# A graph network: blocks of edges shared out anew between TensorE and GpSimd in the edge layer

### What is the reference?

```python
x = _layernorm(x + _L0_gnn_ref(x, src, dst, L0_gnn_W, L0_gnn_b))
x = _layernorm(x + _L1_gnn_ref(x, edge_weight, src, dst))
x = _layernorm(x + _L2_gnn_ref(x, edge_weight1, src, dst, W1, b1, W2, b2))
x = _layernorm(x + _L3_gnn_ref(x, edge_index, ...))
...
def _L2_gnn_ref(h, e, src, dst, W1, b1, W2, b2):
    x = concatenate([h[src], h[dst], e], axis=1)        # per edge
    m = relu(x @ W1 + b1) @ W2 + b2
    return segment_sum(m, dst, num_segments=h.shape[0])
```

### What does the change do?

Groups 3 and 7 give four blocks to PE and one to POOL, so PE has 32 blocks (30 before) and POOL 18 (20 before). The edge layer's loop counts steps of 25 segments (64, six to a usual group and eight to groups 3 and 7) apart from POOL's chunks (54); `CHUNK_AT` says which chunk, if any, a step takes along. The sorts beside L1's dense blocks go by a table of slots, `SORT_AT`: a slot is one dense block, 100 in both passes; the first twenty sorts come every third slot, the other twelve every third or fourth. The loops of SyncE, GpSimd, ScalarE, TensorE and VectorE follow those tables in the same way; those of TensorE are shown, with VectorE's and SyncE's of the edge layer. ScalarE's sums, GpSimd's sort values, VectorE's sorts and the counts of the histogram (`MOST` in place of `PEG`) are left out here.

```diff
@@ -75,13 +75,13 @@
     assert SLICES * SLICE == AROW and SLICES < GPB
     assert GROUPS % 2 == 0 and JI * GPB % 3 == 0 and JI % 2 == 0 and BPB % 2 == 0 and NPP > 2 * JI
 
-    PEG = 3
-    POG = GT - PEG
-    PE_BLOCKS = [g * GT + POG + i for g in range(GROUPS) for i in range(PEG)]
-    POOL_BLOCKS = [g * GT + i for g in range(GROUPS) for i in range(POG)]
+    PEG = [4 if g in (3, 7) else 3 for g in range(GROUPS)]
+    POG = [GT - n for n in PEG]
+    MOST = max(PEG)
+    PE_BLOCKS = [g * GT + POG[g] + i for g in range(GROUPS) for i in range(PEG[g])]
+    POOL_BLOCKS = [g * GT + i for g in range(GROUPS) for i in range(POG[g])]
     NPE, NPO = len(PE_BLOCKS), len(POOL_BLOCKS)
     CPB = TILES // CHUNK
-    CPG = POG * CPB
     NCH = NPO * CPB
     MSGS = 4
     SLOTS = 2
...
@@ -90,18 +90,33 @@
     HALF = NPP // 2
     VALS = 5
     TPAD = 2 * (TCOL + 1)
-    FROM = [(k * PEG * NPP + CPG // 2) // CPG for k in range(CPG + 1)]
-    SUBS = []
+    PER_STEP = HALF
+    CHUNK_AT, PLACE, SUBS = {}, {}, []
+    FIRST_STEP, CHUNKS_TO = [], []
     for g in range(GROUPS):
-        for k in range(CPG):
-            todo, now = (FROM[k], FROM[k + 1]), []
-            lo = todo[0]
-            while lo < todo[1]:
-                hi = min(todo[1], (lo // NPP + 1) * NPP, lo + 5)
-                now.append((g * PEG + lo // NPP, lo % NPP, (hi - 1) % NPP + 1))
-                lo = hi
+        FIRST_STEP.append(len(SUBS))
+        steps, ours = PEG[g] * NPP // PER_STEP, POG[g] * CPB
+        hosts = [m * steps // ours for m in range(ours)]
+        before_g = sum(POG[:g]) * CPB
+        for k in range(steps):
+            u = len(SUBS)
+            PLACE[u] = (k, g)
+            CHUNK_AT[u] = before_g + hosts.index(k) if k in hosts else None
+            now, lo = [], k * PER_STEP
+            while lo < (k + 1) * PER_STEP:
+                now.append((sum(PEG[:g]) + lo // NPP, lo % NPP, lo % NPP + 5))
+                lo += 5
             SUBS.append(now)
-    SUB_AT = [sum(len(now) for now in SUBS[:c]) for c in range(NCH + 1)]
+        CHUNKS_TO.append(before_g + ours)
+    NST = len(SUBS)
+    FIRST_STEP.append(NST)
+    for u in range(-2 * CPB, 0):
+        PLACE[u], CHUNK_AT[u] = (0, -1), u
+    for k in range(2 * CPB):
+        PLACE[NST + k], CHUNK_AT[NST + k] = (k, GROUPS), NCH + k
+    SORT_AT = [3 * b for b in range(20)] + [60, 63, 67, 70, 73, 77, 80, 83, 87, 90, 93, 97]
+    assert len(SORT_AT) == NPE and all(b - a >= 3 for a, b in zip(SORT_AT, SORT_AT[1:]))
+    SUB_AT = [sum(len(now) for now in SUBS[:u]) for u in range(NST + 1)]
     PIECES = []
     for now in SUBS:
         spans = [(b, min(lo for a, lo, hi in now if a == b), max(hi for a, lo, hi in now if a == b))
...
@@ -741,7 +756,12 @@
                     sp.wait_ge(run_out, 16 * 7)
                     sp.wait_ge(dense_done, before(LINEAR["linear"], L2) * NPP)
 
-                for c in range(lo, hi):
+                for u in range(lo, hi):
+                    if 0 <= u + 2 < NST and CHUNK_AT[u] is None:
+                        load_unit(u + 2)
+                    if CHUNK_AT[u] is None:
+                        continue
+                    c = CHUNK_AT[u]
                     i = c // CPB + 2
                     if c % CPB == 0 and 0 <= i < NPO:
                         start = start_of(POOL_BLOCKS[i])
...
@@ -759,8 +779,8 @@
                         sp.dma_start(dst_bc[i % 2][0:Q, :], dst_run[bass.ds(start, RUN)].partition_broadcast(Q))\
                           .then_inc(bc_in, 16)
                         sp.dma_start(hot_dst[i % 2][Q:P, :], e_rows[:, bass.ds(start, RUN)]).then_inc(bc_in, 16)
-                    if 0 <= c + 2 < NCH:
-                        load_unit(c + 2)
+                    if 0 <= u + 2 < NST:
+                        load_unit(u + 2)
 
             def load_unit(u):
 
...
@@ -839,16 +859,16 @@
                         load_a(k, 0)
                         if MATRIX[k] == WEIGHTS:
                             first = (L1A, L1B).index(k) * GROUPS
-                            load_sort(first // 2 * 3 + 2)
-                            for g in range(1, GROUPS):
-                                load_a(k, g)
+                            for g in range(GROUPS):
+                                if g:
+                                    load_a(k, g)
                                 if k == L1A and g == 3:
                                     store_e()
-                                b = (first + g) // 2 * 3
-                                for b in (b + 3, b + 4) if g % 2 else (b + 2,):
-                                    if b < NPE:
+                                at = (first + g + 1) * GT
+                                for b in range(2, NPE):
+                                    if at <= SORT_AT[b] < at + GT or (at == GT and SORT_AT[b] < GT):
                                         load_sort(b)
-                                if k == L1B:
+                                if k == L1B and g:
                                     store_nodes(k, g - 1, mode)
                             if k == L1B:
                                 load_edges_of_blocks(-2 * CPB, 0)
...
@@ -1567,49 +1583,32 @@
 
                 first = (L1A, L1B).index(k) * GROUPS
                 for g in range(GROUPS):
-                    a = (first + g) // 2 * 3
                     turn_sums, *nodes = node_steps(k, g, "linear", back=1) if g else [lambda: None]
                     turn_rows, product = nodes or [lambda: None] * 2
 
-                    def even(b):
+                    def sorts(b):
+                        slot = (first + g) * GT + b
                         if b == 0:
                             turn_sums()
-                            if a:
-                                sort_half(a - 1, 1)
-                            sort_base(a)
+                        if b == 1 and nodes:
+                            pe.wait_ge(base_used, sum(at < slot for at in SORT_AT))
+                            pe.wait_ge(slot_out, 2 * (sum(at + 2 < slot for at in SORT_AT) - 1))
                         if b == 1:
-                            if nodes:
-                                pe.wait_ge(base_used, a + 1)
                             turn_rows()
+                        if slot - 3 in SORT_AT:
+                            sort_half(SORT_AT.index(slot - 3), 1)
+                        if nodes and (b == 2 or b == 1 and (slot in SORT_AT or slot - 2 in SORT_AT)):
+                            pe.wait_ge(turned_sb, count(WITH_CAT, k, g - 1))
+                        if slot in SORT_AT:
+                            sort_base(SORT_AT.index(slot))
                         if b == 2:
                             product()
-                            sort_half(a, 0)
-                            if a:
-                                sort_slots(a - 1)
-                        if b == 3:
-                            sort_half(a, 1)
-                            sort_base(a + 1)
-
-                    def odd(b):
-                        if b == 0:
-                            turn_sums()
-                            sort_half(a + 1, 0)
-                            sort_slots(a)
-                        if b == 1:
-                            if nodes:
-                                pe.wait_ge(slot_out, 2 * (a + 1))
-                            turn_rows()
-                            sort_half(a + 1, 1)
-                        if b == 2:
-                            if nodes:
-                                pe.wait_ge(turned_sb, count(WITH_CAT, k, g - 1))
-                            sort_base(a + 2)
-                            product()
-                        if b == 4:
-                            sort_half(a + 2, 0)
-                            sort_slots(a + 1)
-
-                    dense(k, g, odd if g % 2 else even)
+                        if slot - 2 in SORT_AT:
+                            sort_half(SORT_AT.index(slot - 2), 0)
+                            if slot > 2:
+                                sort_slots(SORT_AT.index(slot - 2) - 1)
+
+                    dense(k, g, sorts)
                 turn_sums, *nodes = node_steps(k, GROUPS - 1, "linear")
                 turn_sums()
                 if k == L1B:
...
@@ in edges_pe @@
-                for c in range(FIRST, NCH + NORM_STEP + 1):
-                    k, g = c % CPG, c // CPG
-                    units = len(SUBS[c]) if 0 <= c < NCH else 0
+                for u in range(FIRST, NST + NORM_STEP + 1):
+                    (k, g), c = PLACE[u], CHUNK_AT[u]
+                    units = len(SUBS[u]) if 0 <= u < NST else 0
                     if units:
-                        unit(c, 0)
-                    if 1 <= c <= NCH:
-                        collect_unit(c - 1, len(SUBS[c - 1]) - 1)
-                    if 0 <= c + 2 < NCH:
+                        unit(u, 0)
+                    if 1 <= u <= NST:
+                        collect_unit(u - 1, len(SUBS[u - 1]) - 1)
```

(132 more changed lines are left out.)

43 lines of the change are left out of this document (20 added, 23 removed).

### Where does the old version spend its time?

The page is one execution under the profiler, slowest core; times in us unless marked ns, Lnnn a source line. Parts: engine busy times, 40 slices in busy tenths (PEclk is TensorE's granted clock), DMA queues, the critical chain, the costliest instruction groups (busy, mean ns, idle before and its releaser), DMA issues.

```text
span 3671.0 us, 127161 instructions
## 1 busy us (share of the span) xinstructions
PE 3079.1 (84%) x56384; PEld 2912.8 (79%) x56384; DVE 2212.2 (60%) x2894; ACT 1012.1 (28%) x2184; POOL 1231.6 (34%) x1252
## 2 busy tenths in 40 slices
PE   0777999999998788988888858887778767799998
PEld 0667999999998688888888847777667657799898
DVE  8986676667676776666777765565545555511122
ACT  0016777777776000000000012222222212200000
POOL 4588200000001111111111237777777776411100
PEclk9988999999998799999999968988888888999999
DMA  4315877777778599998889834444444444499797
GB/s 126 105 46 181 281 281 279 269 280 285 266 274 293 234 386 374 382 386 356 358 360 364 356 113 137 145 144 142 143 136 133 132 128 135 145 361 345 292 389 312
DMA packets 285690, 904.35 MB, mean 246 GB/s; under 512 B 97944, under 2 KB 162702, under 8 KB 256850
## 3 DMA queue, kind: packets, MB, share of 16 engines
q1 hardware_dynamic: 235802, 857.37, 60.6%
q0 software_dynamic: 35520, 36.44, 5.8%
q10 hardware_dynamic: 13832, 2.70, 0.4%
HBM read 644.17 MB, written 252.83 MB: 244 GB/s over the span
## 4 chain that ended last, share of the span: by engine, by line
issue 32%; PE 22%; DMA 15%; POOL 12%; DVE 11%; SPq 2%; POOLq 2%; DVEq 2%; ACT 0%; ACTq 0%
DMA stream<-sorted_edges 9%; PE ps L1459 8%; POOL stream L936 8%; PE ps L1454 6%; DMA stream<-a_weights 5%; PE ps L1562 2%; POOL wend L909 2%; POOL stream L916 2%; PE ps L1642 2%; DVE operand_room L2300 1%; SPq L784 1%; DVE junk L1780 1%; DVE operand_room L2318 1%; DVEq L2326 1%; PE ps L1673 1%
## 5 line engine op out<-in xcount | busy, mean ns | idle before, releaser
L936 POOL DMA_INDIRECT stream<-table,stream x660 | 771.1, 1168 | 258.4 <-issue 199.7
L1411 PE MATMUL ps<-operand_room 64*128 64x50 bf16 (+1 forms) x18750 | 636.2, 221 | 41.6 <-DVE operand_room L2023 15.3
L1411 PEld LDWEIGHTS ps<-operand_room 64*128 64x128 bf16 x18750 | 614.0, 163 | 67.8 <-POOLq L578 15.2
L1459 PE MATMUL ps<-stream,node_room 125*64 125x125 f32 x10000 | 580.3, 277 | 57.6 <-DMA stream<-a_weights 48.6
L1459 PEld LDWEIGHTS ps<-stream,node_room 125*64 125x64 f32 x10000 | 558.5, 140 | 68.1 <-DMA stream<-a_weights 54.7
L1115 ACT CAST stream<-ps 128x500 bf16<-128x500 f32 (+2 forms) x700 | 431.1, 633 | 220.9 <-PE ps L1411 184.1
L1115 ACT COPY stream<-ps 128x500 f32<-128x500 f32 (+2 forms) x700 | 421.8, 619 | 0.0
L1673 PE MATMUL ps<-operand_room,stream 125*128 125x64 bf16 x3000 | 210.9, 198 | 153.2 <-DVEq L2374 139.8
L1454 PE MATMUL ps<-operand_room,stream 125*125 125x192 bf16 x3750 | 320.4, 247 | 4.4 <-POOLq L578 4.4
L1454 PEld LDWEIGHTS ps<-operand_room,stream 125*125 125x125 bf16 x3750 | 314.8, 137 | 4.7 <-POOLq L578 4.7
L1673 PEld LDWEIGHTS ps<-operand_room,stream 125*128 125x128 bf16 x3000 | 163.1, 101 | 188.4 <-DVEq L2374 144.5
(11 more groups left out here) (293 smaller groups left out, 4568.8 us busy)
## 6 DMA issues: line engine op xcount, KB each, us to landing
stream<-a_weights SPq DMA_DIRECT2D x100, 3125.0 KB, 15.0
a_weights<-stream SPq DMA_DIRECT2D x500, 312.5 KB
stream<-a_counts SPq DMA_DIRECT2D x100, 1562.5 KB, 9.1
a_counts<-stream SPq DMA_DIRECT2D x500, 156.2 KB
stream<-sorted_edges SPq DMA_DIRECT2D x80, 781.2 KB
node_room<-sorted_edges SPq DMA_DIRECT2D x40, 781.2 KB
stream<-dst_run SPq DMA_DIRECT2D x20, 1031.2 KB
stream<-table,stream POOLq DMA_INDIRECT x660
```

What stands on the lines that cost most here:

```text
L936: pool.indirect_dma_start(emsg[s][:, t, :], None, tables[L2][:, :], bass.IndirectOffsetOnAxis(src_t[j % 3][:, at:at + 1], 0))\
L1411: ins = pe.matmul(out if step == 0 else out[:, 1:2], low[s][rows_a, :, t], planes[s][rows_a, t // TI, what, :, t % TI], start=step == 0, s ...
L1459: ins = pe.matmul(ps_sum[SUM_BANK[MATRIX[k]][b]][half:half + D, 0:Q], tab_in_of(k)[0:Q, h, :], a[0:Q, h, :], start=h < 2, stop=h >= NPP - 2)
```

### How long did it take before?

| what | us |
|---|---|
| time, median of 3 runs (lowest to highest) | 3692.85 (3672.53 to 3712.68) |
| time of the profiled execution | 3672.83 |
| its span | 3671.0 |
| PE busy | 3079.1 (84%) |
| DVE busy | 2212.2 (60%) |
| ACT busy | 1012.1 (28%) |
| POOL busy | 1231.6 (34%) |

### What was predicted before the run?

The prediction took the ring of edge loads to bound the edge layer: 43 us more for its steps, 5 to 15 us for sorts, about 10 us back, giving 3738 us, slower by about 1.2%, range 3675 to 3790 us.

### Faster or slower?

New time over old: 1.0236, so slower.

The changed kernel took 3775.65 us (median of 10 runs, 3742.41 to 3798.05) beside 3692.36 us for the kernel before (10 runs, 3647.35 to 3712.68): slower by 2.4%, ratio 1.0236 with a 95% interval of 1.0189 to 1.0283. The ratio is that of the means of the runs that count as fast; that of the medians is 1.0226. The profiled execution has a span of 3772.3 us, 101.3 us more than before.

The account below looks back on a forecast made before the run.

Parts of the forecast that it names:

- the mechanism in the edge layer: Edge layer: the three-buffer ring of sorted-edge loads, 30 us each to land, sets the pace late in the stage, not POOL.
- the term for the sorts: Beside L1's dense blocks: two more sorts, 4.9 us of PE each for the halves alone, and closer places; 5 to 15 us more.
- six chunks less: Edge layer: POOL's chunks fall from 60 to 54, by itself worth 97 us, but the chain waits for the loads.
- four steps more: Edge layer: steps rise from 60 to 64; ten without a chunk at 14.5 us less six at 17, 43 us more.
- less some 10: About 10 us may come back, as the destination loads are fewer.
- A step without a chunk: Edge layer: ten such steps spare PE spreading and collecting but keep the 30 us landing; 14 to 15 us each.
- The strongest rival: Edge layer: if POOL's traffic slows the loads, POOL's 54 chunks set the stage, about 3620 us; faster by over 1%: 0.15.

### Why it was slower, and by more than forecast

The prediction said 3738 us (3675 to 3790), slower by 1.2%; it was 3775.65 us, slower by 2.4%. That is inside the range, which is wide, and twice the change that was forecast. The direction and the mechanism in the edge layer were right, and the term for the sorts was much too small.

**The main cause: sorts whose ranks wait behind a group's sums, nearly all of them started at the fifth block of a group.** The dense passes of L1 grew from 887.1 to 949.9 us, 62.8 us of the 101.3 us by which the two traces differ. The step that failed is the term for the two more sorts, put at 5 to 15 us from PE's work per sort and the idle time that PE already had. What the runs showed is that place counts more than number. With 30 sorts, as many as before and nearly the same gaps, but all one slot later, so that ten of them start at a fifth block, the passes took 991.9 us: 105 us more, and 108 us more in the ten groups that follow such a block. With 30 sorts of which twenty came at every third slot, six of them at a fifth block, it was 73 us more. The old positions, 0, 3 and 7 of every ten, have none there. The changed table has four (slots 9, 24, 39 and 54), and the groups behind these took 40 us more than before. A fifth collision lies where the two passes meet: the sort at slot 48 has its ranks behind the sums of the first pass's last group, and PE waits 8.8 us for it:

```profile
1730.98 3.78 PE L1578 MATMUL ps<-operand_room 128*125 128x128 bf16 x33 [8.81 <-DVEq L2326]
```

That group took 7 us more (52.8 for 45.5), and 46.2 us with the 32 sorts spread evenly, where no sort starts at slot 48. So the five collisions are 47 us of the 101. The remaining 15 us are spread over the other fifteen groups, 1 us each, with two sorts more and closer gaps; no run took these apart.

A sort goes back and forth between the engines: PE makes its base, VectorE makes ranks and one-hot matrices from that, and two dense blocks after the base PE multiplies the first of its two halves. How PE comes to wait for a half can be read in the changed kernel's trace. PE, 1767 to 1812 us: start, us, line, instructions, with idle time and its releaser in brackets. The first row shown is the base of the sort at slot 54, a fifth block.

```profile
1767.03 0.96 PE L1568 MATMUL ps<-operand_room,junk 128*128 128x100 bf16 x17
1767.92 5.56 PE L1475 MATMUL ps<-stream,node_room 125*64 125x125 f32 x100
1773.42 1.30 PE L1488 MATMUL ps<-ident,hidT 128*125 128x64 f32 x10
1776.21 7.23 PE L1475 MATMUL ps<-stream,node_room 125*64 125x125 f32 x100 [1.49 <-DMA stream<-a_weights]
1783.37 0.72 PE L1515 MATMUL ps<-ident_pad,cat 125*64 125x125 f32 x5
1794.94 3.75 PE L1578 MATMUL ps<-operand_room 128*125 128x128 bf16 x33 [10.85 <-issue]
```

VectorE in the same time:

```profile
1774.76 0.49 DVE L2118 COPY total<-ps 125x320 f32<-125x320 f32 x1 [9.94 <-PE ps L1488]
...
1780.67 0.48 DVE L2199 COPY cat<-xcur 125x320 f32<-125x320 f32 x1
1781.27 0.38 DVE L2297 TENSOR_REDUCE operand_room<-ps 128x50 bf16<-128x100 f32 x1
1781.74 3.91 DVE L2300 TENSOR_TENSOR_SCAN operand_room<-low_iota,operand_room 128x1800 bf16<-128x1800 bf16 x1
...
1790.10 2.43 DVE L2318 TENSOR_TENSOR operand_room<-junk,operand_room 128x4352 bf16<-128x4352 bf16 x1
1792.45 2.37 DVE L2324 TENSOR_TENSOR operand_room<-operand_room 128x4250 bf16<-128x4250 bf16 x1
```

The base is ready at 1768 us, but in VectorE's order the last group's sums stand ahead of it, and these come only after PE's next dense block: VectorE idles 9.9 us, does 6.4 us of node steps, and begins on the ranks (L2297) at 1781.3 us. Its 13.5 us of ranks and one-hots end at 1794.8 us, and PE, whose order has the half of this sort next, stood for 10.9 us. In the old positions node steps stand between base and ranks as well, for the sort at a group's first block. But there PE turns the sums just before the base, so VectorE needn't wait out another dense block, and PE waited 2.5 to 4.5 us for such a sort; for the four at a fifth block in the changed kernel it was 7.1 to 10.9 us. The Trainium skill, "PSUM — Partial Sum Buffer", section "Engine vs sequencer instructions", says that "ScalarE/VectorE/GpSimdE queues are strict FIFO"; the trace agrees, with ranks whose input was ready standing 13.3 us behind a wait.

That it is VectorE's time is shown by the changed kernel without the 3.9 us scan of each sort: its dense passes took 885.2 us, 65 us less. And the collision couldn't be left out with this split: with gaps of at least three slots, the last sort at slot 97 at the latest, and no start at a fifth block, at most 30 sorts fit, three in ten slots. The two blocks more needed four such starts, and both tables of 32 have just four, the changed one and the one with the sorts spread evenly (951.1 us).

**The edge layer: right in mechanism, and near in size, in part by luck.** The prediction said that the loads of sorted edges, not POOL, set the pace, so that six chunks less bring nothing, and four steps more cost 43 us, less some 10. It was 31.1 us more in the trace, and 20.6 us with the old sorts and the new split. The two groups with four blocks took 22 and 26 us more than the same groups before, 48 us together where the steps were forecast at 43, and the eight others 17 us less. That the sum comes within 2 us of the forecast is luck: with the same split the layer took 1045 to 1065 us in kernels that differ only in L1's sorts, and with the old one 1024 to 1049 us. POOL's gathers fell by 87 us, and its wait for PE rose by 138 us. That the loads set the pace is shown by the changed kernel with half the bytes in each load: the layer took 908.3 us in place of 1055.6, and POOL no longer waited for PE.

**A step without a chunk,** put at 14 to 15 us, can't be priced by itself: in the two groups with four blocks most steps, with a chunk or without, took 12.4 to 16 us from one comparison of edges on VectorE to the next, and single ones took 17 to 25 us, where the ring's load was late. The mean there is 15.8 us a step, where it was 17.1 before.

**The strongest rival** in the prediction, that light steps would let POOL's 54 chunks set the stage, with 3620 us, didn't happen in the change. With half the bytes loaded POOL did set the pace. That this run took 3620.90 us, just what the rival gave, is chance: its layer took 908 us, where 54 chunks at 16.2 us are 875, and it has the 64 us of the sorts in it, which the rival hasn't.

**What it left out.** The histogram of edges by block is counted for five bounds a group and not four (`MOST + 1`). One of its comparisons on VectorE, 46 times, before and after:

```profile
L1848 DVE TENSOR_TENSOR stream<-bound_s,operand_room x46: 852/859/914, 94.7 to 214.5; 128x1360 bf16<-128x1360 int16 x46
```

```profile
L1848 DVE TENSOR_TENSOR stream<-bound_s,operand_room x46: 1030/1038/1093, 94.7 to 220.3; 128x1700 bf16<-128x1700 int16 x46
```

That is 0.18 us times 46, 8 us, and the first dense block starts 6.5 us later (7 to 11 us in the other kernels with this split). The description of the change names `MOST`, and the prediction passed it over.

**The sizes together:** 63 us for the sorts where 5 to 15 were forecast, 31 us for the edge layer where 33 were, 6.5 us for the histogram where none was. These are of two traces. By the means of some ten executions each the sorts weigh less: the new split with the old 30 sorts, which has the edge layer's and the histogram's part, was slower by 1.3% (0.9 to 1.7), the whole change by 2.4% (1.9 to 2.8). That leaves about 1.0%, an estimated 38 us and by the intervals some 15 to 61, for the sorts. That sorts alone can cost that much is clear of the noise: with the old split and 30 sorts, six of them at a fifth block, the kernel was slower by 1.8% (1.3 to 2.3, four executions).

What stays open: 15 us of the sorts' loss aren't tied to one cause. Nor is it known why the edge layer varies by some 20 us with the same split; each kernel was traced once, and executions of the kernel before differ by up to 65 us. To let VectorE take the ranks ahead of the sums at a fifth block wasn't tried.

### What carries over to other kernels?

When work is woven into the gaps of a loop, its place against the loop's other fixed steps can cost more than its amount: here one slot's shift of the same 30 sorts cost 105 us, and the two sorts more, with their places, 63. Before moving such a piece, read on the slower engine what stands in its order between the piece's input and its output, and what that waits for. And work moved off an engine is worth nothing while a ring of loads sets the pace; 87 us less on POOL became 138 us more of its waiting.

### What did the runs show of the hardware?

I hadn't expected the edge loads to be slow with DMA engines 45% busy. The share of each queue in the time of 16 engines, 2200 to 3150 us before, and 1300 to 2100 us, where the matrix is loaded:

```profile
q1 hardware_dynamic: 25860, 108.49, 29.6%
```

```profile
q1 hardware_dynamic: 30159, 290.12, 88.6%
```

29.6% of 16 engines is the time of 4.7 engines, and 29.8% after the change (2300 to 3250 us), 4.8; moving 108 MB in 950 us, it is 114 GB/s, where the matrix's loads reach 363 GB/s. The Trainium skill, "DMA: Bandwidth & Descriptors", section "Why a DMA increments its semaphore by 16 and not by 1", says that a DMA is spread over the largest number of engines up to 16 that divides the slowest dimension of both its source and its destination. For the 125 partitions of these loads that would be five. The trace agrees: from 2700 to 3100 us of the kernel before, five packets of q1 are under way at once for 66% of the time, four for 17%, and more than six for 2%; from 1300 to 2100 us it is sixteen for 69%. No run here changed the number of partitions, so that these are the cause isn't shown.

PE's clock paid for the waits too. PE stood idle from 1784 to 1795 us in the changed kernel, the wait shown above. The granted clock in that stretch and in the next, the last figure but two (the page's 1.0 is 2.4 GHz, and 0.5 is 1.2 GHz):

```profile
1786.00:1800.00 14.00, 5.06 (x49) 5.06 (x51) 9.42 (x11) 0.53 (x3) 0.00 (x0) 0.52 0.78 327
1800.00:1812.00 12.00, 12.00 (x204) 11.63 (x203) 7.76 (x8) 0.86 (x3) 3.38 (x8) 0.99 0.11 19
```

The half of a sort right behind the wait took 3.75 us, and the next one, of as many matmuls, 2.24 us. Over the dense passes the granted clock was 0.91, and 0.94 before, and the same 10,000 dense matmuls kept PE busy for 587.5 us in place of 580.3.
